# A gated-slot-attention and layernorm/FP8-linear kernel: the row factor of w moved to three engines, a new loop order on every engine, and a reordered closing stage

**Trace summary.** One profiled execution on the slowest core, in us unless ns is written; L12 is line 12 of the kernel. 1 busy time (PEld: TensorE's weight loads), 2 busy tenths in 40 slices (PEclk: granted clock), 3 DMA queues, 4 the chain that ended last, 5 costly groups with the idle time before them and its releaser, 6 DMA issues.

```text
span 4119.8 us, 77089 instructions
## 1 busy us (share of the span) xinstructions
PE 3938.2 (96%) x23332; PEld 3083.8 (75%) x23332; DVE 3731.8 (91%) x6893; ACT 3138.2 (76%) x9096; POOL 1182.5 (29%) x1606
## 2 busy tenths in 40 slices
PE   8899999999999999999999999999999999999975
PEld 4478787877777878787878787877777777777762
DVE  6699999999999999999999999999999999999865
ACT  5887777777777777777777777777777777777763
POOL 0032323232323232323232323232333232323320
PEclk9999999999999999999999999999999999999985
DMA  5611111111111111111111111111111111111101
GB/s 212 259 50 42 39 42 32 49 32 50 32 49 32 49 33 42 39 42 39 42 39 42 32 50 32 49 32 50 32 45 36 42 39 42 39 42 32 32 6 41
DMA packets 174120, 202.40 MB, mean 49 GB/s; under 512 B 53906, under 2 KB 132500, under 8 KB 169492
## 3 DMA queue, kind: packets, MB, share of 16 engines
q1 hardware_dynamic: 173716, 197.47, 14.7%
HBM read 152.32 MB, written 44.04 MB: 48 GB/s over the span
## 4 chain that ended last, share of the span: by engine, by line
PE 80%; ACT 10%; DVE 6%; issue 3%; POOL 0%; ACTq 0%; DMA 0%; SPq 0%; DVEq 0%; POOLq 0%
PE bank L587 20%; PE bank L884 6%; PE bank L701 5%; PE bank L731 4%; PE bank L612 4%; PE bank L635 3%; PE bank L825 3%; PE bank L771 3%; PE bank L856 3%; PE bank L777 3%; PE bank L657 3%; ACT EL L1100 3%; PE bank L855 3%; PE bank L814 3%; PE bank L867 2%
## 5 line engine op out<-in xcount | busy, mean ns | idle before, releaser
L1418 DVE SCALAR_TENSOR_TENSOR y<-xb,cw,y 128x512 f32<-128x512 f32 x1536 | 1267.2, 832 | 37.3 <-ACT y L1058 1.0
L587 PE MATMUL bank<-hT,wh 128*128 128x512 f32 x2048 | 946.0, 595 | 12.7 <-DMA hT<-hT_d 7.6
L587 PEld LDWEIGHTS bank<-hT,wh 128*128 128x128 f32 x2048 | 360.6, 191 | 323.8 <-issue 287.2
L1749 POOL TENSOR_SCALAR cvv<-wq 128x4 f32<-128x4 f32 x128 | 29.5, 231 | 1451.7 <-ACT ysq L1074 1451.7
L1110 ACT ACTIVATE qc<-bank,cn 128x128 f32<-128x128 f32 x512 | 174.1, 370 | 255.0 <-PE bank L657 255.0
L1057 ACT ACTIVATE xb<-bank 128x512 f32<-128x512 f32 x512 | 306.0, 598 | 80.5 <-PE bank L587 34.0
L1424 DVE SCALAR_TENSOR_TENSOR y<-th,y 128x512 f32<-128x512 f32 x512 | 350.9, 686 | 10.4 <-ACT th L1066 10.4
L1461 DVE TENSOR_TENSOR pr<-bank,ER 128x512 f32<-128x512 f32 x512 | 328.8, 684 | 24.1 <-PE bank L777 10.4
L1058 ACT ACTIVATE y<-bank,cw 128x512 f32<-128x512 f32 x512 | 349.3, 682 | 0.0
L701 PEld LDWEIGHTS bank<-eye,EL 128*128 128x128 f32 x2048 | 244.0, 141 | 139.0 <-issue 131.2
L1066 ACT ACTIVATE th<-y 128x512 f32<-128x512 f32 x512 | 330.5, 645 | 12.7 <-DVE y L1424 0.4
(11 more groups left out here) (179 smaller groups left out, 10380.9 us busy)
## 6 DMA issues: line engine op xcount, KB each, us to landing
hT<-hT_d SPq DMA_DIRECT2D x128, 512.0 KB, 3.6
g_d<-zs SPq DMA_DIRECT2D x32, 1024.0 KB, 5.3
gl<-g_d SPq DMA_DIRECT2D x128, 256.0 KB, 4.0
h<-h_d SPq DMA_DIRECT2D x128, 256.0 KB, 4.1
wh<-in_wqkvw SPq DMA_DIRECT2D x16, 512.0 KB, 4.8
Al<-qc SPq DMA_DIRECT2D x512, 1.0 KB
Pn<-pp SPq DMA_DIRECT2D x512, 1.0 KB
xa<-in_x SPq DMA_DIRECT2D x8, 512.0 KB, 8.6
```

The source lines that it names most:

```text
L587: t = mm(PJ[i][:], lhsT=wh[:, hp(n), k, ORDER[i], :], rhs=hT[:, par(n), k, :], start=k == 0, stop=k == KT - 1)
L1418: STT(out=y[:, par(n), w, :], in0=xb[:, w, 1 + j:1 + j + NT], scalar=cw[:, hp(n), w, j:j + 1], in1=y[:, par(n), w, :], op0=ALU.mult, op1=A ...
```

**Old kernel.**

| | before |
|---|---|
| median of 3 runs | 4121.84 us |
| profiled execution, time / span | 4121.61 us / 4119.8 us |
| TensorE (PE) busy | 3938.2 us, 96% |
| VectorE (DVE) busy | 3731.8 us, 91% |
| ScalarE (ACT) busy | 3138.2 us, 76% |
| GpSimd (POOL) busy | 1182.5 us, 29% |
| chain that ended last | PE 80%, ACT 10%, DVE 6%, issue 3% |
| mean granted TensorE clock | 0.984 of full |

**Reference program.**

```python
# x: (2, 2048, 256) f32; 16 heads, all head sizes 128; 4 taps of causal convolution
h = layernorm(x)
q, k, v, w = (silu(short_conv(h @ W, c)) for W, c in ((Wq, cq), (Wk, ck), (Wv, cv), (Ww, cv)))
w = l2norm(w)                                  # per head: w * rsqrt(sum(w*w) + 1e-6)
g = log_sigmoid(h @ Wf1 @ Wf2); beta = sigmoid(h @ Wb)
# scan over time, per head
Sk = Sk * exp(g)[None, :] + k[:, None] * (beta * w)[None, :]
Sv = Sv * exp(g)[:, None] + (beta * w)[:, None] * v[None, :]
a  = softmax(q @ Sk * SCALE); o = a @ Sv
# output of a head
o = o * rsqrt(mean(o*o) + 1e-5) * norm_w * sigmoid(h @ Wg1 @ Wg2 + bg2)
x = x + concat(o) @ Wo
# closing stage
y = layernorm(x)
x_scale = amax(|y|) / 358.4; w_scale = max(amax(|y|), amax(|weight|)) / 358.4
x = x + fp8_round(y / x_scale) * x_scale @ (fp8_round(weight / w_scale) * w_scale).T + bias
```

**Change tried.**

- The row factor of w: VectorE adds the epsilon and multiplies by beta (`w_norm`, `w_factor`), GpSimd keeps only the power (`w_power`). 
- Each engine's list of steps per slot is put in another order, across the three blocks too: for instance the masking of the decays by `a_decay(.., 0..3)`, the transposes of the scores and the gate product are done one slot earlier, and `qk_products(.., 0)` one slot later in the list. All eight PSUM banks are given out anew, with the waits that go with that.
- The scaling of Wo by norm_w moves from GpSimd to ScalarE.
- Last head: the sums of x come from the accumulator of the VectorE instruction that adds the output product; ScalarE takes squares and absolute deviations only, chunk by chunk between other steps. The last block's mean and variance no longer use `bn_stats`/`bn_aggr` but the same sums and a square pass on ScalarE.
- Closing stage: ScalarE scales block i + 2 before it copies the transposes of block i; VectorE rounds and adds before it masks block i + 3; the bias enters each product bank by one matmul over 64 rows (high and low part in rows 0 and 32) instead of two over one row.
- The squares of the output norm are still summed by TensorE (`o_norms`).

```diff
-        PJ = (X[1], X[0], X[1], O)
-        SSA = (X[0], X[1], Z[0], Z[1])
-        SSB = (L[1], L[0], Z[1], O)
+        PJ = (X[0], O, L[0], X[0])
+        SSA = (Z[0], O, L[0], L[1])
+        SSB = (Z[1], X[0], Z[0], X[1])
...
             def slot(p):                      # TensorE
                 a, b, c = p, p - 1, p - 2
-                if 0 <= b < BLKS:
+                if a < BLKS:
+                    project(a, 0)
+                    project(a, 1)
+                if 0 <= c:
+                    a_transposes(c)
+                if 0 <= b < BLKS:
+                    qk_products(b, 0)
                     qk_products(b, 1)
...
                 if a < BLKS:
                     step_sums_b(a, 0)
+                if 0 <= b < BLKS:
+                    scores_in_chunk(b, 0)
+                if a < BLKS:
                     step_sums_a(a, 0)
-                if 0 <= b < BLKS:
-                    scores_in_chunk(b, 0)
-                if a < BLKS:
                     step_sums_b(a, 1)
+                    w_norms(a)
...
                 if 0 <= c:
                     out_products(c, 0)
                     o_norms(c)
+                if 0 <= b < BLKS:
+                    states(b, 3)
+                    score_transposes(b)
+                if 0 <= c:
                     out_products(c, 1)
-                if a < BLKS:
-                    qk_products(a, 0)
+                if 0 <= b < BLKS:
+                    gate_product(b)
...
-                    for k, w in enumerate((fbh, fbl)):
-                        mm(dst[:], lhsT=msr[0:1, 0:P], rhs=w[:], start=k == 0, stop=False)
+                    mm(dst[:], lhsT=pickr[:], rhs=fbp[:], start=True, stop=False)
...
-            def x_sums(n):                    # ScalarE
-                act.wait_ge(oacc.handle, oacc.at(n, 4))
-                for c in range(C):
...
-                    fn(osq[:, c % 2 * HID:(c % 2 + 1) * HID], xa[:, k, :], ACT.Copy, accum_out=xsum[:, k:k + 1]).then_inc(x_sum, 1)
...
+            def x_part(n, c):
+                x_square(n, c)
+                k = (n - LAST) * C + c
+                act.wait_ge(x_sqs, k + 1)
+                fn(xdev[:, n % 2, c, :], xa[:, k, :], ACT.Abs, bias=xnm[:, k:k + 1]).then_inc(x_dev, 1)
...
             for i in range(BLOCKS):           # ScalarE, closing stage
-                turned(i)
                 if i + 2 < BLOCKS:
                     scaled(i + 2)
+                turned(i)
...
+            def w_norm(n):                    # VectorE
+                dve.wait_ge(cpow.handle, cpow.at(n - 1, 1))
+                dve.wait_ge(wsq.handle, wsq.at(n, 4))
+                TS(cvv[:], wq[:], 4.0 * L2EPS, None, ALU.add).then_inc(cv.handle, 1)
+
+            def w_factor(n):
+                dve.wait_ge(uevac.handle, uevac.at(n - 1, 8))
+                dve.wait_ge(vcs.handle, vcs.at(n - 1, 4))
+                dve.wait_ge(qcs.handle, qcs.at(n - 1, 4))
+                dve.wait_ge(cpow.handle, cpow.at(n, 1))
+                x = n % PER_HEAD * C
+                TT(cn[:], cpw[:], beta[:, head(n), x:x + C], ALU.mult).then_inc(cnat.handle, 1)
...
                 STT(out=xc, in0=OUT[c // 2][:, (c % 2) * HID:(c % 2 + 1) * HID], scalar=rr[:, c:c + 1],
-                    in1=xc, op0=ALU.mult, op1=ALU.add).then_inc(oacc.handle, 1)
+                    in1=xc, op0=ALU.mult, op1=ALU.add, **total(n, c)).then_inc(oacc.handle, 1)
...
-            for c in range(C):
-                v.bn_stats(fstat[:, c, :], xa[:, z + c, :]).then_inc(f_stat, 1)
-            for c in range(C):
-                hold(dve, "dve", f_stat, c + 1)
-                v.bn_aggr(fmv[:, c, :], fstat[:, c, :]).then_inc(f_aggr, 1)
+            TS(xnm[:, z:], xsum[:, z:], -1.0 / HID, None, ALU.mult).then_inc(x_mlast, 1)
...
             for i in range(BLOCKS):           # VectorE, closing stage
-                if i + 2 < BLOCKS:
-                    masked(fu[:, i % 2, :], fm[:, i % 2, :], i + 3)
                 if i + 1 < BLOCKS:
                     quantise(i + 1)
                 if i > 0:
                     add_out(i - 1)
+                if i + 2 < BLOCKS:
+                    masked(fu[:, i % 2, :], fm[:, i % 2, :], i + 3)
...
-            def w_factor(n):                  # GpSimd
-                if n == 0:
-                    pool.wait_ge(pr_bset, 1)
-                pool.wait_ge(wsq.handle, wsq.at(n, 4))
-                gp.tensor_scalar(cvv[:], wq[:], 4.0 * L2EPS, None, ALU.add).then_inc(cv.handle, 1)
+            def w_power(n):
                 pool.wait_ge(cv.handle, cv.at(n, 1))
                 gp.tensor_tensor(cpw[:], cvv[:], half[:], ALU.pow).then_inc(cpow.handle, 1)
```

More of the change, by code:

```diff
@@ L79, in program @@
         X, L, Z, S, O = bank[0:2], bank[2:4], bank[4:6], bank[6], bank[7]
-        PJ = (X[1], X[0], X[1], O)
-        SSA = (X[0], X[1], Z[0], Z[1])
-        SSB = (L[1], L[0], Z[1], O)
[L84 to L92, removed]
+        PJ = (X[0], O, L[0], X[0])
+        SSA = (Z[0], O, L[0], L[1])
+        SSB = (Z[1], X[0], Z[0], X[1])
+        QK = L[1]
+        KVT = (X[1], O)
+        UT = (Z[0], X[0], X[1], X[1])
+        SU = (Z[1], L[0], L[0], Z[0])
+        SCR = (L[1], X[1], Z[1], L[0])
+        STT, STR, ATR, GT = L[0], X[1], Z[1], L[1]
+        PPD, PPA, PPB = X[1], O, L[1]
+        OQ, OUT = X[0], (Z[1], O)
+        WT = S
         FTR, FMM, FWB = Z, ((X[0], X[1]), (L[1], O)), L[0]
         LAST = BLKS - PER_HEAD
+        ROWS = 32
         xa = sb("xa", [P, CHUNKS, HID])
@@ L640, in w_norms @@
                 pe.wait_ge(silu.handle, silu.at(n, 1))
[L641 to L644, removed]
+                if n > 2:
+                    pe.wait_ge(rsv.handle, rsv.at(n - 3, 2))
+                elif n > 0:
+                    pe.wait_ge(wsq.handle, wsq.at(n - 1, 4))
                 for c in range(C):
@@ L663, in kv_transposes @@
                 if j == 0:
[L664 removed]
+                    if n > 0:
+                        pe.wait_ge(sexp.handle, sexp.at(n - 1, 4))
+                    else:
+                        pe.wait_ge(expB.handle, expB.at(n, 4))
                 elif j == 1:
[L666 to L667 removed]
+                    if n + 1 < BLKS:
+                        pe.wait_ge(pevac.handle, pevac.at(n + 1, 4))
+                    elif n > 1:
+                        pe.wait_ge(oacc.handle, oacc.at(n - 2, 4))
                     else:
[L669 removed]
+                        pe.wait_ge(expN.handle, expN.at(n, 2))
                 for c in range(2):
@@ L873, in out_products @@
                     if n % PER_HEAD == 0:
-                        pe.wait_ge(wos_set, head(n) + 1)
+                        pe.wait_ge(wos_set, 2 * head(n) + 2)
                 if j == 0:
@@ L1166, in gate @@
                 if n % PER_HEAD == 0:
-                    act.wait_ge(wos_set, head(n) + 1)
+                    act.wait_ge(wos_set, 2 * head(n) + 2)
                 act.wait_ge(ogs.handle, ogs.at(n - 1, 1))
@@ L1170, in gate, with out_weights @@
                 fn(gt[:], GT[:], ACT.Tanh, bias=bgh[:, hp(n):hp(n) + 1], scale=0.5).then_inc(gth.handle, 1)
+            def out_weights(h):
+                p = h % 2
+                if h == 0:
+                    act.wait_ge(ones_set, 4)
+                if h > 1:
+                    act.wait_ge(wops.handle, wops.at(PER_HEAD * (h - 1) - 1, 2))
+                act.wait_ge(w2_in[p], 48 * (h // 2 + 1))
+                fn(bgh[:, p:p + 1], bg[:, p:p + 1], ACT.Copy, scale=0.5).then_inc(wos_set, 1)
+                fn(wos[:, p, :], wo[:, p, :], ACT.Copy, scale=nwh[:, 0:1]).then_inc(wos_set, 1)
@@ L1207, in x_devs, with x_square @@
-            def x_devs(n):
-                act.wait_ge(x_peak, n - LAST)
-                for c in range(C):
-                    k = (n - LAST) * C + c
-                    t = fn(xdev[:, c, :], xa[:, k, :], ACT.Abs, bias=xnm[:, k:k + 1])
-                t.then_inc(x_dev, 1)
+            def x_square(n, c):
+                if c == 0:
+                    act.wait_ge(x_mean, n - LAST + 1)
+                    if n > LAST + 1:
+                        act.wait_ge(x_peak, n - LAST - 1)
+                k = (n - LAST) * C + c
+                fn(xdev[:, n % 2, c, :], xa[:, k, :], ACT.Square, bias=xnm[:, k:k + 1], accum_out=xsq[:, k:k + 1]
+                   ).then_inc(x_sqs, 1)
@@ L1234, in slot @@
                 if a < BLKS:
+                    evacuate(a, 0)
                     evacuate(a, 1)
-                    evacuate(a, 2)
-                if LAST <= p - 4:
-                    x_squares(p - 4)
-                    x_devs(p - 4)
-                if LAST <= p - 3:
-                    x_sums(p - 3)
+                if 0 <= b < BLKS:
+                    qk_copy(b, 0)
+                    qk_copy(b, 1)
+                    qk_copy(b, 2)
+                    qk_copy(b, 3)
+                    v_copy(b, 0)
+                    kv_copy(b, 0)
+                    v_copy(b, 1)
+                if a < BLKS:
+                    evacuate(a, 2)
```

(101 more changed lines are left out.)

427 lines of the change are left out of this document (163 added, 264 removed).

**Outcome.** Change in run time: +1.6%.

The changed kernel takes 4190.25 us, the median of four runs (4184.59 to 4191.78), against 4121.55 us for the kernel before: a ratio of 1.0164 with a 95% interval of 1.0146 to 1.0182. It is slower, by 69 us.

What follows compares the result with a forecast made beforehand. The prediction took TensorE to set the main loop's pace and VectorE to limit the closing stage. Savings of 16 + 9 + 15 + 3 + 4 = 47 us gave 4075 us, range 4030 to 4120 us.

Steps and rivals of the forecast that it cites:

- A new order can win only TensorE's gaps: Main loop: no matmul leaves a slot, so reordering wins only TensorE's idle time, at most 65 us over 128 slots.
- a gain of 16 us: Main loop: about a quarter of TensorE's gaps was expected to go, 16 us.
- VectorE gets two tiny instructions per slot and stays below TensorE: Main loop: the factor of w adds two tiny VectorE instructions per slot, leaving VectorE less busy than TensorE.
- The last head, 9 us foreseen: Last head: taking sums off ScalarE and spreading its statistics by chunk returns about half of TensorE's idle time, 9 us.
- The closing stage, 15 + 3 + 4 us foreseen: Closing stage: scaling first saves 15 us over six rounds, one bias matmul for two 3, shorter last-block statistics 4.
- The 4 us for shorter statistics: Closing stage: the shorter statistics of the last block save 4 us.
- The strongest way to the other side: Main loop: a late wait for a bank or w's factor costs 0.6 us a slot, giving 4168 us; slower 0.16.

**Why the prediction was wrong.**

The forecast was 4075 us, faster; measured were 4190 us, slower by 1.6%, outside the range of 4030 to 4120 us.

**"A new order can win only TensorE's gaps" was the step that failed.** The prediction took TensorE for the pace of the main loop, because it was busy for 235.8 of 240 us and VectorE for 225.2, and so put the loop down as a gain of 16 us, with nothing for a loss. From the 1st to the 120th output-norm power (119 slots) the loop took 97.6 us more. The matmuls stayed the same, about 21,065 in that stretch; TensorE's idle time rose from 60.8 to 127.2 us, and its busy time, in which short waits can hide because the ends of matmuls are modelled, from 3445.0 to 3476.2 us. Two causes account for 71 of the 97.6 us, and neither stood in the sum.

**The order of SyncE's list, 40 us.** In 14 of the 16 heads the five weight loads of the next head are issued once, and the new order puts them ahead of the gather of the masked products P, a short transfer on which TensorE waits. They hold the queue for 2.3 to 3.6 us, and TensorE stands 1.3 to 3.1 us until the gather lands; that slot took 32.24 us where it had taken 29.28. With the gather alone put back ahead of the weight loads the kernel took 4149.8 us instead of 4190.3, and the slot 29.77 us. The prediction's sum has no term for the DMA queue.

**GpSimd's split of the gates beside a VectorE instruction that reads two SBUF tensors, 34 us.** In the new order the second half of the split starts 0.3 us before `twice_silu(.., 3)`, the last of VectorE's four silu steps of a slot, which then takes 1.4 to 1.5 us instead of 0.68 in 102 of 119 slots, in the stretch where TensorE waits for VectorE. The Trainium skill ("SBUF — State Buffer", section "Who interferes with whom") says that a VectorE instruction with two SBUF inputs contends with a GpSimd instruction that reads SBUF, and that the order of issue decides which of them blocks. By that rule, the trace agrees: GpSimd's instruction started first, and VectorE's ends 0.55 us behind its end. With the split alone held back until VectorE reads PSUM, the instruction took 0.63 us, the slot 29.70 us instead of 30.02, the kernel 4156.3 us. With both put right it took 4112.3 us, 9 us under the kernel before.

The split came to stand there by an earlier collision. In the new order VectorE's product of two SBUF tensors starts directly behind the output norm and ahead of GpSimd's power of that norm, which then takes 1.9 us instead of 1.05, and GpSimd runs everything up to the split behind it without a gap. In the 17 slots in which the power was not lengthened, the silu step was not either. A run with the power alone put right was not made.

**"VectorE gets two tiny instructions per slot and stays below TensorE"** held by the letter: the two are small, and VectorE was busy for 227.7 of 240 us, TensorE for 230.8. With the factor of w back on GpSimd alone, the kernel with both repairs took 4116.4 us instead of 4112.3, so the change loses nothing by it. But the busy sum did not say who sets the pace. VectorE's mean over all four silu steps rose from 684 to 836 ns, which is 0.61 us a slot that no line of the diff adds; the chain of waits went from 80% TensorE and 6% VectorE to 48% and 32%.

**What is left of the loop's loss, 26.7 us, is open.** With both causes put right, TensorE's idle time is nearly back (66.9 us against 60.8) and its busy time is 20.6 us longer for the same matmuls. The chain shows TensorE without a gap for 23.7 us and then VectorE for 5.8 us, in a ring of 29.7 us; when the one VectorE instruction on which TensorE waited at its end was moved out of that ring, TensorE's wait there went and another ring of 29.7 us took its place, and the time fell by 6 us only. Two candidates stand in the trace of the kernel with both repairs and were not tried. The power of the output norm still takes 1.9 us, and VectorE waits 0.30 us for it in 106 of 128 slots, 32.5 us in all (before: 4.0 us). And VectorE's convolution steps (taps) that run beside GpSimd's masking product `Ad` are lengthened; but so was one a slot in the kernel before, and the mean over all of them rose only from 833 to 860 ns, 0.3 us a slot.

**The last head, 9 us foreseen.** Right in kind and too small: from the 120th power to the last, last head and drain together, 16.5 us less. TensorE's idle time in the 120 us that the prediction had read fell from 19.0 to 6.9 us at the same place of the head, so 12 us came from where they were expected. The granted clock in that stretch also rose, from 0.92 to 1.00; no run separates what that gave.

**The closing stage, 15 + 3 + 4 us foreseen.** Measured from the last power to the end: 19.1 us less. The round of a block went from 7.95 to 5.23 us (5.4 foreseen) and the bias from 1.15 to 0.72 us a bank (half foreseen). From the scaling of the weight on, 76.1 us became 55.4. The 4 us for shorter statistics did not come: from the last add of the output product to that scaling it took 10.6 us before and 12.2 us after. The statistics themselves did get shorter, from 9.4 to 6.3 us, but then GpSimd's reduction over the partitions started 4.8 us after its operand was ready, where it had started 0.1 us after. In all eight kernels that were run GpSimd stands idle for 5.5 to 6.4 us between the last power of the statistics and this reduction; in the kernel before, VectorE's maxima and ScalarE's deviations ran in that time. What holds GpSimd the profile does not show.

**The strongest way to the other side** named a wait that ends late in each slot, 0.6 us a slot and 4168 us. Such a wait is there: TensorE stands 0.6 us a slot for VectorE's last decay, and the ordinary slot is 0.65 us longer. But it is a wait for data that VectorE delivers late. The factor of w was not it, the new banks were not tested by themselves, and the 40 us of the DMA queue were not in it, so that 4168 us came near to 4190 is in part luck.

**What to carry to other kernels.**

When a diff reorders the lists of several engines, lay GpSimd's instructions beside VectorE's for one slot and look for pairs that both read SBUF, with two SBUF inputs on VectorE's side. Such an instruction that is held up counts as busy, so the busy sum hides it; the mean duration of one instruction, compared between the two kernels, shows it. A single short instruction taken out from between two others (0.41 us here) can turn the order in which a pair starts. Read the list of the DMA queue as well: a short transfer on which TensorE waits must stand ahead of bulk loads that nobody waits for. A reordering around an engine that is 98% busy can win at most its gaps, 61 us here, while the busy sums set no bound to what it can lose, so put a repair and a new order into separate changes: here a gain of 36 us at the end was hidden by 98 us in the loop.

**What the runs showed of the hardware.**

A GpSimd power of 128x4 elements took 1.05 us when it started 0.10 us before a VectorE product of two SBUF tensors (117 of 119 slots of the kernel before), and 1.88 us when it started 0.20 us behind it (102 of 119 slots of the kernel after). The product took 1.22 us in both cases. The Trainium skill ("SBUF — State Buffer", section "Summary: rules for kernel authors") has the second one to issue blocked until the first finishes; for the product behind the small power the trace differs, it was not lengthened, and the measurement decides.

Short stalls of TensorE in the loop did not fix by their length alone whether the clock fell. In the kernel after, the gather that lands late made 14 stalls of 1.3 to 3.1 us; one, of 2.4 us, was followed by half clock, and the others, among them one of 3.1 us, were not. With the split alone held back, five of the 14 stalls there were followed or met by it, the shortest 1.9 us, the longest 3.4 us. The one stretch of the kernel after, by columns: us, then busy time and count of TensorE's matmuls, its weight loads, VectorE, ScalarE and GpSimd, then the granted clock, the DMA engines' share and GB/s. The clock is 1.00 during the stall, then 0.50, that is 1.2 instead of 2.4 GHz.

```profile
2194.00:2197.50 3.50, 1.18 (x11) 0.98 (x9) 2.29 (x4) 1.28 (x7) 0.00 (x0) 1.00 0.38 113
2197.50:2199.00 1.50, 1.44 (x10) 1.47 (x11) 0.72 (x2) 0.00 (x0) 0.00 (x0) 0.80 0.00 0
2199.00:2201.50 2.50, 2.50 (x11) 2.31 (x10) 0.70 (x2) 0.60 (x1) 0.00 (x0) 0.50 0.00 0
```

In the last head of the kernel before, TensorE stood still for 3.2 to 3.9 us five times between 3840 and 3990 us, and each time half clock followed; after the change its stalls at that place were 1.2 us long and the clock stayed at 1.00. The issue of one weight load held SyncE's queue for 0.33 to 0.43 us as a rule; in four of the 14 slots of the kernel after one load or more held it longer, up to 1.8 us, for a reason that no row shows.
